# Staging the gate and up weights of a sparse feed-forward in eight buffers of their own

## The chip, the cores and the metric

One NeuronCore of one Trainium2 chip runs the whole program; the other seven have nothing to do. The metric is the device time of one execution in microseconds (us), as the median of several runs. The engines of the core are called PE (TensorE), DVE (VectorE), ACT (ScalarE), POOL (GpSimd) and SP (SyncE). SP does nothing here but issue DMA transfers from HBM into the on-chip memory, in the order in which its program lists them.

## The reference

The program is a small perceiver: 64 latent tokens (2 x 32, width 512) and 1024 context tokens (2 x 512, width 512) go through two layers. All arithmetic is in float32.

```python
x = x + L0_xattn(layernorm(x), ctx)   # 32 heads, 8 key/value heads, head size 128, biases
x = x + L0_attn(layernorm(x))         # the sparse feed-forward, below
x = x + L0_ffn(layernorm(x))          # w12 (1024x512), silu(x1) * x2, w3 (512x512)
x = x + L1_xattn(layernorm(x), ctx)   # cross-attention with rms-normed q and k
x = x + L1_attn(layernorm(x))         # causal attention over the 32 latents, rope
x = x + L1_ffn(...)                   # ternary weights, gelu
```

The sparse feed-forward, whose weights the change stages elsewhere, has I = 1376 hidden units:

```python
s = silu(x @ w_gate.T)                # w_gate, w_up: 1376 x 512; w_down: 512 x 1376
_, idx = top_k(-abs(s), 688)          # the half of each row with the smallest magnitude
s[rows, idx] = 0
out = (s * (x @ w_up.T)) @ w_down.T
```

## The kernel before

The cross-attention of a layer runs in four pairs of key/value heads (`NP = 4`). For each pair, PE computes queries, keys and values (each key and value product in three passes of a split float format, line 520), and runs four units of scores, softmax, transposed probabilities and outputs. The work of the next pair fills the gaps between the units. It is dealt out by `bank_plan` (line 81), which sets one order for everything that takes one of the three PSUM banks `bankA`. PE executes that order strictly.

In the last pair of layer 0 there is no next pair. The gaps are filled by 22 weight tiles instead: 11 of `w_gate` ("wg", t = 0 to 10) and 11 of `w_up` ("wu"), each 128 rows of 512 floats (256 KB; the last of each kind 96 rows). PE transposes such a tile in four 128-column pieces (`weight_tile`, line 603, recorded at lines 612 and 614). ACT or DVE copies the result into `gT` (in `kv`) or `uT` (in `late`). The gaps take 3, 4, 4, 4 and 3 tiles, and the last 4 follow at the end. Then the residual is normed and the gate and up products run (line 780). While DVE searches the threshold of the top-k by bisection (lines 1413 to 1431), PE works on keys and values of layer 1 and transposes the 11 `w_down` tiles ("wd"), the 8 of `w12` and the 4 of `w3`. Behind the search stand the masked product (1441 to 1446), the transposes of its result (791), and the down product (800).

All those tiles pass through eight staging buffers, `stage` (line 200), which are `wq_sb`, the query weight buffer, cut in eight. `stage_order` (line 328) is the one list of 45 tiles (wg, wu, wd, w12, w3), and tile i takes buffer i mod 8. `load_stage` (line 384) makes SP wait, before it issues tile i, until PE has transposed tile i - 8 (line 388). The first eight wait for the last query product of layer 0, ("Q", 0, 3), which frees `wq_sb`. PE waits on the semaphore `d_st` of the buffer before it transposes (line 607).

SP issues in program order and stands at each wait. The order around the last pair is on lines 414 to 430: the last query weights, eight staged tiles, `wo_sb` for the third pair, the weights `wk_in` and `wv_in` of layer 1's first pair, `wo_sb` for the fourth pair (2 MB; it waits for `w_done`, that is until PE has used the third pair's, line 380), then the other 14 gate and up tiles and eight of `w_down`, `wk_in` and `wv_in` again, and so on.

`kv` has three slots. Layer 0 uses two of them; `gT` lies over the first and a part of the third. `late` holds `uT`, later the transposed `w_down` and `w3`.

Of the kernel before, what the change touches and what calls it, by code (L numbers as in the profile page):

```python
# [32 lines left out]
P = 128  # L33
B, L, D = 2, 32, 512
T = B * L
S = 512
KT = D // P
NH, NKV, HD = 32, 8, 128
G = NH // NKV
NP = NKV // 2  # L40
I1 = 1376
IT = -(-I1 // P)
# [9 lines left out]
STG = 8  # L52
# [103 lines left out]
def perceiver(nc, cst, at, x, ctx_4096, L0_xattn_Wq, L0_xattn_bq, L0_xattn_Wkv, L0_xattn_bkv, L0_xattn_Wo,  # L156
# [3 lines left out]
    order, loops, fills = bank_plan()  # L160
# [3 lines left out]
    with ExitStack() as stack:  # L164
# [6 lines left out]
        def sem(name):  # L171
            return stack.enter_context(nc.semaphore(name))
# [16 lines left out]
        ident, ones = const("ident"), const("ones").broadcast_to([P, P])  # L189
# [7 lines left out]
        PAIR = 4 * KLEN + 8 * 2 * HD  # L197
        kv = sb("kv", [P, 3 * PAIR])
        late = sb("late", [P, IT * D + 4 * D])
        stage = wq_sb[:, :, :].rearrange("p k n -> p (k n)").rearrange("p (s n) -> p s n", s=STG)  # L200
# [84 lines left out]
        d_ctx = [sem(f"d_ctx{i}") for i in range(8)]  # L285
        d_wq0 = [sem(f"d_wq0_{k}") for k in range(KT)]
        d_wk, d_wv, d_wq, d_wo, d_late, d_out = [sem(n) for n in ("d_wk", "d_wv", "d_wq", "d_wo", "d_late", "d_out")]
        d_st = [sem(f"d_st{i}") for i in range(STG)]

        a_full = sem("a_full")  # L290
# [24 lines left out]
        def full(eng, name):  # L315

            eng.wait_ge(a_full, use[name] + 1)
# [7 lines left out]
            return a_free[use[name] % NA]  # L325


        stage_order = [n for n in order if n[0] in ("wg", "wu", "wd", "w12", "w3")]
        staged = {n: i for i, n in enumerate(stage_order)}

        def tile_rows(t):
            return min(P, I1 - t * P)
# [14 lines left out]
        def _(sp):  # L347
            def load_kv(n, parts="kv"):
                layer, p = n
                i = load_at[n]  # L350
                if i:

                    prev = kv_loads[i - 1]
                    if prev[0] == "lat":
                        full(sp, ("LN", 1, prev[1]))
                    else:
                        sp.wait_ge(lo_done, 2 * (splits.index(prev) + 1))
                        sp.wait_ge(hi_done, 2 * (splits.index(prev) + 1))
                c = slice(2 * HD * p, 2 * HD * (p + 1))
                if layer == 0:  # L360
                    wk, wv = L0_xattn_Wkv[:, c], L0_xattn_Wkv[:, NKV * HD + 2 * HD * p:NKV * HD + 2 * HD * (p + 1)]
                else:
                    wk, wv = L1_xattn_Wk[:, c], L1_xattn_Wv[:, c]
                if "k" in parts:
                    sp.dma_start(wk_in[:, :, :], wk.rearrange("(k p) n -> p k n", p=P)).then_inc(d_wk, 16)
                if "v" in parts:
                    sp.dma_start(wv_in[:, :, :], wv.rearrange("(k p) n -> p k n", p=P)).then_inc(d_wv, 16)
# [6 lines left out]
            def load_wo(layer, p):  # L374
                if (layer, p) == (0, 0):
                    full(sp, ("ctx", 7))
                elif p == 0:
                    sp.wait_ge(h_done, 1)
                else:
                    sp.wait_ge(w_done, layer * (NP + 2) + p)  # L380
                sp.dma_start(wo_sb[:, :, :], WO[layer][8 * HD * p:8 * HD * (p + 1), :]
                             .rearrange("(h p) n -> p h n", p=P)).then_inc(d_wo, 16)

            def load_stage(n):
                i = staged[n]
                kind, t = n

                full(sp, stage_order[i - STG] if i >= STG else ("Q", 0, NP - 1))
                dst = stage[:, i % STG, :]
                if kind == "wd":  # L390
                    r = tile_rows(t)
                    dst = dst.rearrange("p (a n) -> p a n", a=4)[:, :, 0:r]
                    src = L0_attn_w_down[:, t * P:t * P + r].rearrange("(a p) n -> p a n", p=P)
                else:
                    w = {"wg": L0_attn_w_gate, "wu": L0_attn_w_up, "w12": L0_ffn_w12, "w3": L0_ffn_w3}[kind]
                    r = tile_rows(t) if kind in ("wg", "wu") else P
                    dst, src = dst[0:r, :], w[t * P:t * P + r, :]
                sp.dma_start(dst, src).then_inc(d_st[i % STG], 16)

            for t, d in enumerate(d_ctx):  # L400
                r = (t % 4) * P
# [10 lines left out]
            load_wo(0, 1)  # L412
            load_kv((0, 3))
            load_wq(0, 3)
            for n in stage_order[:STG]:
                load_stage(n)
            load_wo(0, 2)
            load_kv((1, 0))
            load_wo(0, 3)
            for n in stage_order[STG:2 * IT + STG]:  # L420
                load_stage(n)
            load_kv((1, 1))
            for n in stage_order[2 * IT + STG:3 * IT + STG]:
                load_stage(n)
            load_kv((1, 2))
            for n in stage_order[3 * IT + STG:]:
                load_stage(n)
            load_wq(1, 0)
            load_kv(("lat", 0))
# [21 lines left out]
        def _(pe):  # L451
# [151 lines left out]
            def weight_tile(name):  # L603

                kind, t = name
                i = staged[name]
                pe.wait_ge(d_st[i % STG], 16 * (i // STG + 1))
                r = P if kind in ("w12", "w3") else tile_rows(t)
                a = take(name)
                for k in range(KT):  # L610
                    if kind == "wd":
                        mm = pe.transpose(a[0:r, k * P:(k + 1) * P], stage[:, i % STG, k * P:k * P + r], ident)
                    else:
                        mm = pe.transpose(a[:, k * P:k * P + r], stage[0:r, i % STG, k * P:(k + 1) * P],  # L614
                                          ident[0:r, 0:r])
                mm.then_inc(a_full, 1)

# [139 lines left out]
            a = take(("rows",))  # L757
# [15 lines left out]
            for w, dst, s, names in ((gT, bankS, gate_done, "wg"), (uT, bankTO, up_done, "wu")):  # L773
                emptied(pe, (names, IT - 2))
                emptied(pe, (names, IT - 1))
                for c in range(2):
                    for k in range(KT):
                        for h in range(2):
                            o = h * HALF + c * CW
                            mm = pe.matmul(dst[h * T:(h + 1) * T, c, 0:CW], xT[:, k, :], w[:, k, o:o + CW],  # L780
                                           start=(k == 0), stop=(k == KT - 1))
# [5 lines left out]
            for n, ts in enumerate((range(8), range(8, IT))):  # L787
                a = take(("sT", n))
                for t in ts:
                    r = tile_rows(t)  # L790
                    mm = pe.transpose(a[0:r, (t % 8) * T:(t % 8 + 1) * T], gs[:, t * P:t * P + r], ident[0:T, 0:T])  # L791
# [6 lines left out]
            for t in range(IT):  # L798
                r, half = tile_rows(t), t % 2
                mm = pe.matmul(bankW[half * T:(half + 1) * T, :], sT[0:r, t, :], dT[0:r, t, :],  # L800
                               start=(t < 2), stop=(t >= IT - 2))
# [9 lines left out]
            for k in range(KT):  # L811
                for h in range(2):
                    mm = pe.matmul(bankS[h * T:(h + 1) * T, 0, :], xT[:, k, :], w12T[:, k, h * 512:(h + 1) * 512],
                                   start=False, stop=(k == KT - 1))
# [10 lines left out]
            for k in range(KT):  # L825
                half = k % 2
                mm = pe.matmul(bankW[half * T:(half + 1) * T, :], xT[:, k, :], w3T[:, k, :],
                               start=(k == 1), stop=(k >= 2))
# [14 lines left out]
            a = take(("aQ",))  # L843
# [5 lines left out]
            for k in range(KT):  # L849
                mm = pe.matmul(a[:, 256:512], xTT[:, k, :], aWkv[:, k, :], start=(k == 0), stop=(k == KT - 1))  # L850
# [745 lines left out]
```

## Time and profile before

| | |
|---|---|
| median of 3 runs | 497.71 us (496.02 to 498.12) |
| span of the profiled execution | 494.6 us, 7397 instructions |
| so around the span, against the runs | 1.4 to 3.5 us, 3.1 at the median |
| PE busy | 441.7 us (89%) |
| DVE busy | 233.4 us (47%) |
| ACT busy | 175.3 us (35%) |
| POOL busy | 78.9 us (16%) |
| DMA | 64.37 MB, mean 130 GB/s |
| chain that ended last | PE 67%, DVE 22%, DMA 4%, ACT 2% |

The profile is one execution, taken by the hardware profiler. The span runs from its first to its last instruction. Busy times are sums over an execution whose stages have different limits, so they don't say what a stage waits for; the chain of waits does. It is followed back from the last instruction, at each step to what released it. A line of the timeline gives start, duration, engine, source line, operation, destination and sources, and in brackets how long the engine was idle before and what ended that. The granted clock of PE is 1.00 at 2.4 GHz and 0.50 at 1.2 GHz.

### The profile page before, as it was taken

To read this page: it belongs to the slowest core of one execution; us is meant where nothing else is said; L and a number is where in the kernel's file an instruction comes from. 1 tells how busy PE (TensorE), PEld (TensorE's weight loads), DVE (VectorE), ACT (ScalarE), POOL (GpSimd) and SP (SyncE) were. 2 spreads that over 40 slices of the span, in tenths; PEclk is the share of its full clock that TensorE was granted. 3 is DMA by queue.
4 is the path that set the end of the run, shared out by engine and by line. 5 is a ranking of instruction groups with operands and counts; after the bars stand their busy time and mean duration, and the time that the engine had idled before them with its cause. 6 is when DMAs were issued, how large, how long until landed. Compare 5 with 4: busy or idle time off the path is not lost.

```text
span 494.6 us, 7397 instructions
## 1 busy us (share of the span) xinstructions
PE 441.7 (89%) x2856; PEld 331.2 (67%) x2856; DVE 233.4 (47%) x496; ACT 175.3 (35%) x517; POOL 78.9 (16%) x89
## 2 busy tenths in 40 slices
PE   6999999999999799999991039999999999999984
PEld 5596894795796676799990016577656866865652
DVE  4213232233133442899999962133542443643555
ACT  3312412322322434557672002136436326343020
POOL 4311011011012002214032001030133004000001
PEclk9999999999999899999997558999999999999998
DMA  8953302900930983045306000595646513040000
GB/s 302 365 204 114 142 1 85 342 2 1 313 112 5 340 250 119 3 122 154 125 6 235 14 2 0 172 357 195 234 121 225 188 52 119 2 170 1 0 1 11
DMA packets 40290, 64.37 MB, mean 130 GB/s; under 512 B 2398, under 2 KB 20990, under 8 KB 40256
## 3 DMA queue, kind: packets, MB, share of 16 engines
q1 hardware_dynamic: 39776, 63.64, 37.4%
q8 instruction: 23, 0.38, 0.3%
q10 hardware_dynamic: 224, 0.23, 0.2%
q14 instruction: 11, 0.09, 0.1%
q0 software_dynamic: 256, 0.04, 0.0%
HBM read 63.77 MB, written 0.13 MB: 129 GB/s over the span
## 4 chain that ended last, share of the span: by engine, by line
PE 67%; DVE 22%; DMA 4%; ACT 2%; issue 2%; SPq 1%; POOL 1%; POOLq 0%; DVEq 0%
PE bankA L520 28%; PE bankTO L697 6%; PE bankW L714 6%; DVE work L1428 5%; PE bankA L500 5%; DVE work L1414 5%; PE bankS L668 5%; PE bankTO L677 3%; DMA wq_sb<-in_L_attn_w_gate 2%; DMA wq_sb<-in_L_xattn_Wq 2%; DVE small L1416 2%; PE bankW L800 2%; PE bankA L614 2%; PE bankA L565 1%; PE bankTO L701 1%
## 5 line engine op out<-in xcount | busy, mean ns | idle before, releaser
L520 PE MATMUL bankA<-wv_hi,ctx_hi 128*128 128x256 f32 x256 | 74.7, 292 | 0.0
L520 PE MATMUL bankA<-wv_hi,ctx_lo 128*128 128x256 f32 x256 | 72.4, 283 | 0.0
L520 PE MATMUL bankA<-wv_lo,ctx_hi 128*128 128x256 f32 x256 | 72.4, 283 | 0.0
L520 PEld LDWEIGHTS bankA<-wv_hi,ctx_hi 128*128 128x128 f32 x256 | 49.0, 192 | 3.1 <-issue 2.6
L520 PEld LDWEIGHTS bankA<-wv_lo,ctx_hi 128*128 128x128 f32 x256 | 49.1, 192 | 0.6 <-issue 0.5
L520 PEld LDWEIGHTS bankA<-wv_hi,ctx_lo 128*128 128x128 f32 x256 | 49.0, 192 | 0.0
L946 ACT ACTIVATE knat<-bankA 128x128 f32<-128x128 f32 x64 | 16.9, 288 | 66.6 <-PE bankA L520 66.6
L1202 DVE COPY kv<-bankA 128x512 f32<-128x512 f32 (+1 forms) x22 | 14.8, 678 | 50.7 <-PE bankA L520 45.6
L520 PE MATMUL bankA<-wk_hi,ctx_hi 128*128 128x256 f32 x128 | 37.1, 290 | 0.0
L697 PE MATMUL bankTO<-work,kv 128*128 128x128 f32 x256 | 35.7, 283 | 1.0 <-ACT work L1018 0.8
L520 PE MATMUL bankA<-wk_lo,ctx_hi 128*128 128x256 f32 x128 | 36.2, 283 | 0.0
L520 PE MATMUL bankA<-wk_hi,ctx_lo 128*128 128x256 f32 x128 | 36.2, 283 | 0.0
L1129 POOL TENSOR_TENSOR wk_lo<-wk_in,wk_hi 128x1024 fp32r<-128x1024 f32 x8 | 19.0, 2374 | 104.5 <-ACT wk_hi L933 104.5
L697 PEld LDWEIGHTS bankTO<-work,kv 128*128 128x128 f32 x256 | 32.0, 195 | 4.9 <-issue 2.8
L1006 ACT ACTIVATE work<-bankS,small 128x512 f32<-128x512 f32 x32 | 21.9, 686 | 31.8 <-DVE small L1304 22.1
L668 PE MATMUL bankS<-kv,work 128*128 128x512 f32 x64 | 31.8, 599 | 0.0
L1018 ACT ACTIVATE work<-bankTO 128x512 f32<-128x512 f32 x32 | 19.1, 597 | 34.8 <-PE bankTO L677 34.6
L922 ACT ACTIVATE kv<-bankA 128x512 f32<-128x512 f32 (+1 forms) x39 | 22.7, 599 | 23.4 <-PE bankA L520 12.1
L500 PE MATMUL bankA<-wq_sb,xT 128*64 128x512 f32 x128 | 29.8, 599 | 1.1 <-issue 0.6
L714 PE MATMUL bankW<-wo_sb,work 128*64 128x512 f32 x128 | 29.7, 600 | 0.0
L791 PE MATMUL bankA<-csts,work 64*128 64x64 f32 (+1 forms) x11 | 1.4, 316 | 30.0 <-DVE work L1446 30.0
L520 PE MATMUL bankA<-ctx_hi,wk_hi 128*128 128x512 f32 x64 | 28.0, 437 | 0.0
(229 smaller groups left out, 868.0 us busy)
## 6 DMA issues: line engine op xcount, KB each, us to landing
wo_sb<-in_L_xattn_Wo SPq DMA_DIRECT2D x8, 2048.0 KB, 9.0
wq_sb<-in_L_xattn_Wq SPq DMA_DIRECT2D x7, 2048.0 KB, 8.8
wk_in<-in_L_xattn_Wk SPq DMA_DIRECT2D x8, 512.0 KB, 7.3
wv_in<-in_L_xattn_Wv SPq DMA_DIRECT2D x8, 512.0 KB, 8.2
wq_sb<-in_L_ffn_w SPq DMA_DIRECT2D x12, 256.0 KB, 3.6
wq_sb<-in_L_attn_w_gate SPq DMA_DIRECT2D x10, 256.0 KB, 5.4
wq_sb<-in_L_attn_w_up SPq DMA_DIRECT2D x10, 256.0 KB, 6.1
wq_sb<-in_L_attn_w_down SPq DMA_DIRECT2D x10, 256.0 KB, 4.1
```

The lines of the kernel that those rows point to most:

```text
L500: mm = pe.matmul(a[h * T:(h + 1) * T, :], xT[:, k, :], wq_sb[:, k, h * 512:(h + 1) * 512], start=(k == 0), stop=(k == KT - 1))
L520: mm = pe.matmul(dst, st(a, k), mv(b, k), start=(k == 0 and n == 0), stop=(k == KT - 1 and n == 2))
L668: mm = pe.matmul(bankS[:, n % 2, :], q, kT_of(slot)[:, j, b, 0:S], start=True, stop=True)
L697: mm = pe.matmul(o, v_of(slot)[:, 4 * b + k, c], PT[:, n % 2, k, :], start=(k == 0), stop=(k == 3 and not layer))
L714: mm = pe.matmul(bankW[half * T:(half + 1) * T, :], oT[:, h, :], wo_sb[:, h, :], start=first, stop=last)
L922: act.activation(dst, src, ACT.Copy).then_inc(empties(name), 1)
L946: q = act.activation(dst[0:rows, h * HD:(h + 1) * HD], bank(name)[0:rows, h * HD:(h + 1) * HD], ACT.Square, accum_out=sm(64 + 4 * (m % 4) ...
L1006: e = act.activation(Pr[:, r, 0:S], bankS[:, r, :], ACT.Exp, bias=sm(8 * r), accum_out=sm(8 * r + 1))
L1018: act.activation(PT[:, r, :, :], bankT.rearrange("p (k g) -> p k g", k=4), ACT.Copy)\
L1129: pool.tensor_tensor(lo[:, :, :], src[:, :, :], hi[:, :, :].bitcast(F32), ALU.subtract)\
L1414: link(dve.tensor_scalar(junk, hi16, cand, 0.0, ALU.is_lt, ALU.add, accum_out=cnt))
L1428: link(dve.tensor_scalar(junk, lo16, low, 0.0, ALU.is_gt, ALU.add, accum_out=cnt))
```

## The change

The staged tiles fall into two lists. `early` holds the 22 gate and up tiles, and passes through eight new places: five in the free end of `kv`'s third slot, three in the part of `late` behind `uT`. They have semaphores of their own, `d_gu`. The first eight of them wait for nothing. `stage_order` keeps `w_down`, `w12` and `w3` and the eight buffers in `wq_sb`; its first eight tiles wait for the last query product. In SP's program, early tiles 8 to 13 and the first eight `w_down` tiles now stand ahead of `wo_sb` for the fourth pair, and early tiles 14 to 21 behind it.

```diff
--- before.py
+++ after.py
@@ -285,6 +285,7 @@
         d_ctx = [sem(f"d_ctx{i}") for i in range(8)]
         d_wq0 = [sem(f"d_wq0_{k}") for k in range(KT)]
         d_wk, d_wv, d_wq, d_wo, d_late, d_out = [sem(n) for n in ("d_wk", "d_wv", "d_wq", "d_wo", "d_late", "d_out")]
+        d_gu = [sem(f"d_gu{i}") for i in range(STG)]
         d_st = [sem(f"d_st{i}") for i in range(STG)]
 
         a_full = sem("a_full")
@@ -325,8 +326,21 @@
             return a_free[use[name] % NA]
 
 
-        stage_order = [n for n in order if n[0] in ("wg", "wu", "wd", "w12", "w3")]
-        staged = {n: i for i, n in enumerate(stage_order)}
+        early = [n for n in order if n[0] in ("wg", "wu")]
+        stage_order = [n for n in order if n[0] in ("wd", "w12", "w3")]
+        staged = {n: i for names in (early, stage_order) for i, n in enumerate(names)}
+
+        def stage_of(n):
+
+            i = staged[n] % STG
+            if n[0] not in ("wg", "wu"):
+                return stage[:, i, :]
+            if i < 5:
+                return kv[:, PAIR + KT * I1 + i * D:PAIR + KT * I1 + (i + 1) * D]
+            return late[:, KT * I1 + (i - 5) * D:KT * I1 + (i - 4) * D]
+
+        def staged_sem(n):
+            return (d_gu if n[0] in ("wg", "wu") else d_st)[staged[n] % STG]
 
         def tile_rows(t):
             return min(P, I1 - t * P)
@@ -385,8 +399,12 @@
                 i = staged[n]
                 kind, t = n
 
-                full(sp, stage_order[i - STG] if i >= STG else ("Q", 0, NP - 1))
-                dst = stage[:, i % STG, :]
+                if kind in ("wg", "wu"):
+                    if i >= STG:
+                        full(sp, early[i - STG])
+                else:
+                    full(sp, stage_order[i - STG] if i >= STG else ("Q", 0, NP - 1))
+                dst = stage_of(n)
                 if kind == "wd":
                     r = tile_rows(t)
                     dst = dst.rearrange("p (a n) -> p a n", a=4)[:, :, 0:r]
@@ -395,7 +413,7 @@
                     w = {"wg": L0_attn_w_gate, "wu": L0_attn_w_up, "w12": L0_ffn_w12, "w3": L0_ffn_w3}[kind]
                     r = tile_rows(t) if kind in ("wg", "wu") else P
                     dst, src = dst[0:r, :], w[t * P:t * P + r, :]
-                sp.dma_start(dst, src).then_inc(d_st[i % STG], 16)
+                sp.dma_start(dst, src).then_inc(staged_sem(n), 16)
 
             for t, d in enumerate(d_ctx):
                 r = (t % 4) * P
@@ -412,18 +430,22 @@
             load_wo(0, 1)
             load_kv((0, 3))
             load_wq(0, 3)
-            for n in stage_order[:STG]:
+            for n in early[:STG]:
                 load_stage(n)
             load_wo(0, 2)
             load_kv((1, 0))
+            for n in early[STG:STG + 6]:
+                load_stage(n)
+            for n in stage_order[:STG]:
+                load_stage(n)
             load_wo(0, 3)
-            for n in stage_order[STG:2 * IT + STG]:
+            for n in early[STG + 6:]:
                 load_stage(n)
             load_kv((1, 1))
-            for n in stage_order[2 * IT + STG:3 * IT + STG]:
+            for n in stage_order[STG:IT + STG]:
                 load_stage(n)
             load_kv((1, 2))
-            for n in stage_order[3 * IT + STG:]:
+            for n in stage_order[IT + STG:]:
                 load_stage(n)
             load_wq(1, 0)
             load_kv(("lat", 0))
@@ -603,15 +625,15 @@
             def weight_tile(name):
 
                 kind, t = name
-                i = staged[name]
-                pe.wait_ge(d_st[i % STG], 16 * (i // STG + 1))
+                src = stage_of(name)
+                pe.wait_ge(staged_sem(name), 16 * (staged[name] // STG + 1))
                 r = P if kind in ("w12", "w3") else tile_rows(t)
                 a = take(name)
                 for k in range(KT):
                     if kind == "wd":
-                        mm = pe.transpose(a[0:r, k * P:(k + 1) * P], stage[:, i % STG, k * P:k * P + r], ident)
+                        mm = pe.transpose(a[0:r, k * P:(k + 1) * P], src[:, k * P:k * P + r], ident)
                     else:
-                        mm = pe.transpose(a[:, k * P:k * P + r], stage[0:r, i % STG, k * P:(k + 1) * P],
+                        mm = pe.transpose(a[:, k * P:k * P + r], src[0:r, k * P:(k + 1) * P],
                                           ident[0:r, 0:r])
                 mm.then_inc(a_full, 1)
```

SP's order in before, from the first staged tile to the first eight `w_down` tiles (`wo_sb` stands there for the third pair and then for the fourth):

```order
L398 DMA wq_sb<-in_L_attn_w_gate 128x512 [waits a_full] x8
L381 DMA wo_sb<-in_L_xattn_Wo 128x8x512 [waits w_done]
L365 DMA wk_in<-in_L_xattn_Wk 128x4x256 [waits hi_done,lo_done]
L367 DMA wv_in<-in_L_xattn_Wv 128x4x256
L381 DMA wo_sb<-in_L_xattn_Wo 128x8x512 [waits w_done]
L398 DMA wq_sb<-in_L_attn_w_gate 128x512 [waits a_full] x2
L398 DMA wq_sb<-in_L_attn_w_gate 96x512 [waits a_full]
L398 DMA wq_sb<-in_L_attn_w_up 128x512 [waits a_full] x10
L398 DMA wq_sb<-in_L_attn_w_up 96x512 [waits a_full]
L398 DMA wq_sb<-in_L_attn_w_down 128x4x128 [waits a_full] x8
```

The same stretch in the changed kernel:

```order
L416 DMA kv<-in_L_attn_w_gate 128x512 x5
L416 DMA late<-in_L_attn_w_gate 128x512 x3
L395 DMA wo_sb<-in_L_xattn_Wo 128x8x512 [waits w_done]
L379 DMA wk_in<-in_L_xattn_Wk 128x4x256 [waits hi_done,lo_done]
L381 DMA wv_in<-in_L_xattn_Wv 128x4x256
L416 DMA kv<-in_L_attn_w_gate 128x512 [waits a_full] x2
L416 DMA kv<-in_L_attn_w_gate 96x512 [waits a_full]
L416 DMA kv<-in_L_attn_w_up 128x512 [waits a_full] x2
L416 DMA late<-in_L_attn_w_up 128x512 [waits a_full]
L416 DMA wq_sb<-in_L_attn_w_down 128x4x128 [waits a_full] x8
L395 DMA wo_sb<-in_L_xattn_Wo 128x8x512 [waits w_done]
L416 DMA late<-in_L_attn_w_up 128x512 [waits a_full] x2
```

The eight `w_down` tiles have moved from behind all gate and up tiles to the place behind the sixth of the later ones, and with them ahead of the fourth pair's `wo_sb`; eight up tiles stand behind both.

PE's order in the fourth gap of the last pair, before (tiles wu 0 to wu 3; each waits for a bank and for its buffer):

```order
L614 MATMUL bankA<-csts,wq_sb 128x128 [waits a_free1,d_st3]
L614 MATMUL bankA<-csts,wq_sb 128x128 x3
L614 MATMUL bankA<-csts,wq_sb 128x128 [waits a_free2,d_st4]
L614 MATMUL bankA<-csts,wq_sb 128x128 x3
L614 MATMUL bankA<-csts,wq_sb 128x128 [waits a_free0,d_st5]
L614 MATMUL bankA<-csts,wq_sb 128x128 x3
L614 MATMUL bankA<-csts,wq_sb 128x128 [waits a_free1,d_st6]
L614 MATMUL bankA<-csts,wq_sb 128x128 x3
```

And in the changed kernel:

```order
L636 MATMUL bankA<-csts,kv 128x128 [waits a_free1,d_gu3]
L636 MATMUL bankA<-csts,kv 128x128 x3
L636 MATMUL bankA<-csts,kv 128x128 [waits a_free2,d_gu4]
L636 MATMUL bankA<-csts,kv 128x128 x3
L636 MATMUL bankA<-csts,late 128x128 [waits a_free0,d_gu5]
L636 MATMUL bankA<-csts,late 128x128 x3
L636 MATMUL bankA<-csts,late 128x128 [waits a_free1,d_gu6]
L636 MATMUL bankA<-csts,late 128x128 x3
```

Nothing has moved on PE. The tiles come from `kv` and `late`, and the semaphores are those of the new places. `d_gu6` is waited for by the early tile 14, which SP issues behind `wo_sb`.

## Rows read from the trace of the kernel before

**Rows 1.** Page: PE's busy tenths in 40 equal slices of the span.

```profile
PE   6999999999999799999991039999999999999984
```

**Rows 2.** Windows: the search; stretch, its length, each engine's busy time, clock, DMA.

```profile
240.00:250.00 10.00, 10.00 (x84) 9.55 (x83) 9.52 (x17) 6.35 (x23) 1.20 (x2) 1.00 0.28 80
...
280.00:290.00 10.00, 0.00 (x0) 0.00 (x0) 9.65 (x12) 0.00 (x0) 0.00 (x0) 0.50 0.00 0
```

**Rows 3.** Chain of waits, last pair of layer 0 on: start, duration, what.

```profile
160.39 9.91 DMA wq_sb<-in_L_attn_w_gate
...
173.58 0.44 PE bankTO L677 x4
174.02 1.89 PE bankA L614 x16
175.91 0.89 PE bankTO L697 x8
...
178.55 1.87 PE bankW L714 x8
...
193.05 4.87 PE bankS L780 x32
```

**Rows 4.** Timeline of PE, 166 to 172: start, duration, instruction, [idle before].

```profile
166.80 0.60 PE L614 MATMUL bankA<-csts,wq_sb 128*128 128x128 f32 x4
169.43 2.67 PE L614 MATMUL bankA<-csts,wq_sb 128*128 128x128 f32 x12 [2.03 <-DMA wq_sb<-in_L_attn_w_gate]
```

**Rows 5.** Timeline of SyncE's queue: start, time to issue, transfer.

```profile
123.91 3.66 SPq L398 DMA_DIRECT2D wq_sb<-in_L_attn_w_gate  x8
...
129.88 2.42 SPq L367 DMA_DIRECT2D wv_in<-in_L_xattn_Wv  x1
159.36 0.37 SPq L381 DMA_DIRECT2D wo_sb<-in_L_xattn_Wo  x1
159.93 2.02 SPq L398 DMA_DIRECT2D wq_sb<-in_L_attn_w_gate  x3
...
184.59 0.51 SPq L367 DMA_DIRECT2D wv_in<-in_L_xattn_Wv  x1
...
162.54 0.92 SPq L398 DMA_DIRECT2D wq_sb<-in_L_attn_w_up  x2
```

**Rows 6.** Transfers issued near 123.9, 127.3, 159.4 and 159.9: KB, us to landing.

```profile
wq_sb<-in_L_attn_w_gate SPq DMA_DIRECT2D x1, 256.0 KB, 2.6
...
wq_sb<-in_L_attn_w_gate SPq DMA_DIRECT2D x2, 256.0 KB, 5.8
...
wo_sb<-in_L_xattn_Wo SPq DMA_DIRECT2D x1, 2048.0 KB, 9.2
...
wq_sb<-in_L_attn_w_gate SPq DMA_DIRECT2D x1, 256.0 KB, 9.4
```

**Rows 7.** Windows: stretch, length, granted clock, DMA share, GB/s.

```profile
133.00:138.50 5.50, 1.00 1.06 388
...
164.00:168.00 4.00, 1.00 1.04 399
...
178.90:180.60 1.70, 1.00 0.91 261
183.50:185.50 2.00, 1.00 1.11 311
```

**Rows 8.** Windows: stretch, length, PE's busy time, granted clock, DMA share, GB/s.

```profile
166.30:169.70 3.40, 1.37 (x8) 1.00 1.07 362
169.70:173.20 3.50, 3.44 (x19) 0.51 1.07 368
...
293.40:299.50 6.10, 6.04 (x16) 0.50 0.01 3
```

**Rows 9.** Timeline of PE: its first matmuls behind the search.

```profile
291.06 1.43 PE L791 MATMUL bankA<-csts,work 64*128 64x64 f32 x11 [29.99 <-DVE work L1446]
```

## Prediction

> **What bounds the kernel now.** I read the slices of the page first. TensorE (PE) is at 9 tenths in nearly every slice of 12.4 us. It dips to 7 in the 14th (from 161 us) and falls to 1, 0 and 3 in the 22nd to 24th (260 to 297 us) [rows 1]. The windows say what runs in that hole: VectorE (DVE) is busy 9.5 us of 240 to 250 and 9.7 us of 280 to 290, and PE fully in the first and not at all in the second [rows 2]. So the kernel has three stretches. PE bounds layer 0 up to the gate matmuls at 193 us. DVE's search bounds from there to 291 us. PE bounds most of the rest. The chain of waits joins them in one line: the gate matmuls start at 193.05, the search follows, and PE takes over again at 291.06, after 29.99 us without work that DVE ended [rows 3, 9]. Whatever moves the end of layer 0 moves the search, and the end with it.
>
> The chain of the last pair of layer 0 then shows the only long step that is no engine's work: 9.91 us of DMA from 160.39, a gate tile that ends its wait at 170.30 [rows 3]. Call the 22 staged tiles E0 to E21, E0 to E10 the gate ("wg") and E11 to E21 the up tiles ("wu"). PE transposes E0 to E2, E3 to E6, E7 to E10, E11 to E14, E15 to E17 and E18 to E21 in six groups between the score, probability and output steps, strictly in this order. The timeline shows E7 alone at 166.80 and then the 2.03 us wait on the DMA of a gate tile before 169.43, where E8 starts [rows 4].
>
> Why E8 is late stands in SyncE's own rows. At 159.36 it issues the 2048 KB load of wo_sb, at 159.93 E8's [rows 5]. The first lands 9.2 us after its issue (168.5), the second 9.4 (169.4), while E0, issued into an empty queue, landed in 2.6 us [rows 6]. So one queue serves its transfers in the order of issue, and E8 pays for the 2 MB ahead of it. That is the wait to watch.
>
> **The change part by part.**
>
> *Own buffers for E0 to E7.* They need no longer wait for the last query matmul, and are issued right behind the load of the last query weights, instead of at 123.91 [rows 5]. Before, the last of them is issued by 123.91 + 3.66 = 127.6 and lands 5.8 us later, at 133.4 [rows 5, 6], 26 us ahead of E0's transpose, which starts in about the moment of the fourth pair's wo_sb load, 159.36. More slack is worth nothing. The loads of wo_sb and wk_in behind them also go some us earlier; nobody waits for those either. The transposes read kv and late instead of wq_sb, same count and shape: nothing.
>
> *E8 to E13 go ahead of wo_sb.* Each waits for the tile eight before it. E8 to E10 are issued as E0 to E2 are done, about 159.9 to 160.8, and land by 163.7. E11 to E13 keep the issue times that the trace has for them, 162.54, 162.98 and about 163.4, for they wait for E3 to E5 as before [rows 5]. E11 lands at 162.54 + 2.6 = 165.1, and E12 and E13 a transfer each later: 0.262 MB at 388 GB/s is 0.7 us, so E13 is there at 166.5 [rows 6, 7]. Then E8 need not wait. It follows E7 at 167.2, E10 ends at 168.6, outputs and transposes of probabilities take 0.89 + 0.44 [rows 3], and E11 starts at 169.9, against 174.02 before. Up to here PE is 4.1 us ahead.
>
> *Eight w_down tiles now stand ahead of wo_sb, and both ahead of E14.* This is the part that decides. Before, each w_down load took a buffer that a gate or up tile had left and stood behind all of them. Now the eight own wq_sb, whose only condition (last query matmul, 123.9) is long fulfilled. They are issued in one run right behind E13, then wo_sb, then E14. So between E13 and E14 the queue carries 8 x 0.262 = 2.1 MB of w_down and 2.1 MB of wo_sb. Rates, from stretches in which the DMA engines had no gap, or nearly none [rows 7, 8]:
> - wo_sb: 388 GB/s while such a load was in flight (133 to 138.5), 399 and 362 in other stretches of 2 KB rows (164 to 168, 166.3 to 169.7). I take 388: 5.4 us, bounds 5.3 and 5.8.
> - w_down: its rows are 128 floats, 512 B. 311 GB/s from 183.5 to 185.5, when only w_down was moving. I take that, the nearest row: 6.7 us. Bounds: 388 as for long rows, 5.4 us; 261 (178.9 to 180.6, last up tiles and first w_down, not quite full), 8.0 us.
> - E14 itself: 0.7 us.
> E14 lands at 166.5 + 6.7 + 5.4 + 0.7 = 179.3 us, bounds 177.9 and 181.0. The Trainium skill ("DMA: Bandwidth & Descriptors", Specifications) puts the smallest transfer for full line rate at 512 B; by that w_down would move at 388 too and E14 would land 1.3 us earlier. The trace doesn't agree, with 311 against 388, and I go by the row.
>
> SyncE issues these loads in time for that. A wv_in load, which has as many rows as a w_down tile (512), takes 0.51 us to issue at 184.59 and 2.42 at 129.88, behind 3 MB of others [rows 5]. I read that as SyncE held until the queue has room. It delays an issue, but keeps the queue full.
>
> PE, meanwhile, has done E11 to E13 by 171.2 and stands still until 179.3, in the middle of the group. Before, E14 started at 174.02 + 12/16 of 1.89 = 175.4 [rows 3]. **+3.9 us**, bounds +2.4 and +5.6. The tiles behind don't add to it: E15 to E21 stand next to each other in the queue, 0.7 us each, the last by 184, and PE reaches E18 only after E14 + 6.0 us of other work.
>
> *The clock.* In before, the stretch 166.3 to 169.7 had PE busy 1.37 us, and the next 3.5 us were granted 0.51, the lower level of 1.2 GHz [rows 8]. A stop of 8 us will do that at least as surely. After the long stop for the search PE worked 6.1 us at 0.50 before 2.4 GHz came back [rows 8]. Work at the lower level takes twice as long, so 3.4 us of it lose 1.7 and 6.1 us lose 3.0. I take **+2.0 us**, nearer to the row of the same stage. The cold stretch of before (169.7 to 173.2) is no offset, as it lies ahead of the 175.4 from which I count.
>
> *wo_sb for the last pair* lands at 178.6, and its first use is behind E17: hidden. If E14 were not late it would be the next thing late: before, its first use was at 178.55.
>
> *Behind layer 0.* The loads of wk_in and wv_in for the second pair are issued some us earlier, and w_down tiles 0 to 7 are in place early. Both serve the stretch in which DVE bounds and PE then idles [rows 9], so no gain. The stop's end shifts with the search; the 6.1 cold us after it may come out shorter or longer by a lucky or unlucky moment of the clock's return (up to 1.3 either way), mean nothing.
>
> Sum: 3.9 + 2.0 = +5.9 us. The profiled span of 494.6 becomes 500.5. The median of the runs, 497.71, lies 3.1 above that span, and 5.9 on top gives **503.6 us**. Low ends together: 2.4 + 1.7 = +4.1, 501.8. High ends: 5.6 + 3.0 = +8.6, 506.3.
>
> **The rivals.**
>
> *A. The queue wait moves, but is short and the clock stays up.* E14 at its low bound, +2.4, no cold stretch: 500.1. For it: the rates of long rows have been reached in this stage (399), and one stop is little evidence on the clock. Against it: the only like stop in the trace, shorter, was followed by a cold stretch. 10 in 100.
>
> *B. The wait goes and nothing takes its place: faster.* If the 4.2 MB did not stand in E14's way, PE would go on at 171.2 with what it did from 175.4: -4.2 us, 493.5. This needs E14 to overtake. The Trainium skill ("DMA: Bandwidth & Descriptors", Queues, rings and completion order) says that completion is not first in, first out for one issuing engine, which would permit it. It pays only if E14 lands before 175.4, 8.9 us behind E13, so past at least 1.2 of the 4.2 MB at 350 GB/s; the whole 4.2 us need it there by 171.2. Against it: in this trace E8, issued 0.57 us behind wo_sb, landed 0.9 behind it, and so for the wk_in and wv_in loads behind wo_sb at 128 us. 7 in 100, with all else that would be faster.
>
> *C. Slower still.* w_down at 261 GB/s or less, and SyncE so long held by eight loads of 512 short rows each that E14's issue comes late; with a second cold stretch: +8.6 and more, 506.3 to 508. For it: the 2.42 us of one issue [rows 5]. Against it: that hold keeps the queue full, so it costs only if it ends after the last byte ahead. 12 in 100.
>
> *D. The change does in effect nothing,* as E0 to E7 were never late and E14 lands about when it was used before: 497.7. It needs 4.2 MB in 9 us, 467 GB/s; the fastest stretch here ran at 399. 3 in 100.
>
> **How the numbers follow.** Main case 68, A 10, B 7, C 12, D 3. 0.5% is 2.5 us, about what can be told from no change here: below 495.2 is faster, above 500.2 slower. Faster: B, 7. Same: D and half of A, 8. Slower: 85. The range takes in the main case's own 501.8 to 506.3 and reaches down to A and up into C: 499.5 to 506.8.
>
> **What would show it.** In the profile after: the 2.03 us wait before E8 is gone; a new one of 7 to 9 us stands before a transpose with "late" as its source (E14), ended by a DMA of in_L_attn_w_up, near 179; the lower clock is granted around 175 to 183; the gate matmuls start at 199 instead of 193.05; the search keeps its length. If the wait stands before E14 but PE resumes by 176, the rates taken for w_down and wo_sb are wrong. If wo_sb lands ahead of w_down, or E14 ahead of either, the queue is not served in order. If the gate matmuls are at 199 and the time hasn't moved, something behind the search gave it back.

## The result and the profile after

The changed kernel takes 504.66 us in the median (504.28 to 506.02), the kernel before in the same comparison 497.56. The ratio is 1.016, with a 95% interval of 1.013 to 1.018. On another chip it was 504.32 against 496.85, a ratio of 1.015 (1.013 to 1.017). The change makes the kernel slower, by 7.1 us in the first comparison and 7.5 in the second. 503.6 was forecast.

The page after, PE's busy tenths and the granted clock by slices of 12.6 us:

```profile
PE   6999999999999659999994019999999999999984
...
PEclk9999999999999959999998558999999999999998
```

The dip in the last pair of layer 0, a single 7 before [rows 1], is now a 6 and a 5, and the clock falls in the second of them. The busy time of PE has not changed, 441.6 us against 441.7, though a matmul at the lower clock counts with its longer time: PE also worked slowly before, 3.5 us in this stage and 6.1 behind the search [rows 8], against 5.2 and 4.0 now. In sum the loss is idle time, 61.1 us of the span against 52.9.

The chain of waits of after, over the same stretch as [rows 3] (start, duration, what):

```profile
171.50 10.36 DMA late<-in_L_attn_w_up
181.91 1.11 PE bankA L636 x4
183.02 1.71 PE bankTO L719 x8
184.73 0.85 PE bankTO L699 x4
185.58 2.12 PE bankA L636 x12
187.70 1.87 PE bankW L736 x8
...
202.20 4.87 PE bankS L802 x32
```

The 9.91 us of a gate tile's DMA are gone [rows 3], and 10.36 us of an up tile's stand there, 11 us later. The four matmuls at 181.91 are E14, the first tile behind the two 2 MB blocks. PE's timeline has the wait itself, and E8, which was late before [rows 4], without one (brackets: idle before, and what ended it):

```profile
167.36 0.60 PE L636 MATMUL bankA<-csts,late 128*128 128x128 f32 x4
167.79 1.04 PE L636 MATMUL bankA<-csts,kv 128*128 128x128 f32 x8
...
181.91 1.11 PE L636 MATMUL bankA<-csts,late 128*128 128x128 f32 x4 [9.13 <-DMA late<-in_L_attn_w_up]
```

E8 and E9 are the eight matmuls from kv at 167.79, right behind E7. SyncE's queue (start, time to issue, transfer):

```profile
160.50 1.29 SPq L416 DMA_DIRECT2D kv<-in_L_attn_w_gate  x3
163.10 0.82 SPq L416 DMA_DIRECT2D kv<-in_L_attn_w_up  x2
163.98 0.42 SPq L416 DMA_DIRECT2D late<-in_L_attn_w_up  x1
164.44 6.20 SPq L416 DMA_DIRECT2D wq_sb<-in_L_attn_w_down  x8
170.68 0.78 SPq L395 DMA_DIRECT2D wo_sb<-in_L_xattn_Wo  x1
171.50 2.83 SPq L416 DMA_DIRECT2D late<-in_L_attn_w_up  x2
```

And what the transfers issued at 163.98 (E13), 170.68 (wo_sb) and 171.50 (E14) took to land, in us, at the end of each line:

```profile
late<-in_L_attn_w_up SPq DMA_DIRECT2D x1, 256.0 KB, 4.2
...
wo_sb<-in_L_xattn_Wo SPq DMA_DIRECT2D x1, 2048.0 KB, 10.5
...
late<-in_L_attn_w_up SPq DMA_DIRECT2D x1, 256.0 KB, 10.4
```

E13 lands at 168.2, wo_sb at 181.2, E14 at 181.9: in the order of issue. Windows give the rates of the two blocks (stretch, length, granted clock, DMA share, GB/s):

```profile
168.00:173.00 5.00, 1.00 1.18 307
175.60:181.00 5.40, 0.62 1.05 390
```

w_down moves at 307 GB/s, wo_sb at 390. wo_sb's 2.1 MB are 5.4 us, so it began at about 175.8, and w_down had taken the 7.6 us between 168.2 and that.

PE's clock (stretch, length, PE busy, granted clock, DMA share, GB/s):

```profile
172.80:176.90 4.10, 0.00 (x0) 1.00 1.07 341
176.90:181.90 5.00, 0.00 (x0) 0.50 1.05 388
181.90:187.10 5.20, 5.19 (x25) 0.50 1.08 323
187.10:190.50 3.40, 3.40 (x22) 1.00 0.49 160
...
302.60:306.60 4.00, 4.00 (x10) 0.50 0.02 4
```

It falls 4 us into the stop, and PE works its first 5.2 us after it at 1.2 GHz.

The account of the two profiles, between marks that both have. E0 starts at 159.25 before and 159.81 after:

```profile
159.25 1.53 PE L614 MATMUL bankA<-csts,wq_sb 128*128 128x128 f32 x12
```

```profile
159.81 1.53 PE L636 MATMUL bankA<-csts,kv 128*128 128x128 f32 x12
```

The loss is complete at the gate matmuls, and a small part comes back behind the search:

| stretch | before | after | difference |
|---|---|---|---|
| start to E0 | 159.25 | 159.81 | +0.6 |
| E0 to E14 | 16.1 | 22.1 | +6.0 |
| E14 to the gate matmuls | 17.7 | 20.3 | +2.6 |
| gate matmuls to the down product | 100.4 | 100.4 | 0 |
| down product to the end | 201.1 | 200.1 | -1.0 |
| span | 494.6 | 502.7 | +8.1 |

The first line is noise of the start: the twelve profiles of this study have E0 between 159.1 and 159.8, whatever the kernel. The last line is the clock's: PE works 6.1 us of the down product at 0.50 before [rows 8] and 4.0 us of it after, and half of the difference is 1.0. The lines add up to 8.2 because each is rounded.

### The profile page after: what moved, and what is told of

The parts are those of the page before. It is cut to its first block, busy times and chain, and to the rows that moved or that the text cites. A ratio compares the mean times of both kernels' runs of the same rounds, so it can differ in the third digit from the quotient of the medians.

```text
span 502.7 us, 7397 instructions
## 1 busy us (share of the span) xinstructions
PE 441.6 (88%) x2856; PEld 331.7 (66%) x2856; DVE 233.1 (46%) x496; ACT 175.3 (35%) x517; POOL 78.9 (16%) x89
## 4 chain that ended last, share of the span: by engine, by line
PE 67%; DVE 23%; DMA 4%; ACT 2%; issue 2%; SPq 1%; POOL 1%; POOLq 0%; DVEq 0%
PE bankA L542 27%; PE bankTO L719 6%; PE bankW L736 6%; DVE work L1450 5%; PE bankS L690 5%; PE bankA L522 5%; DVE work L1436 5%; PE bankTO L699 3%; DMA late<-in_L_attn_w_up 2%; DMA wq_sb<-in_L_xattn_Wq 2%; DVE small L1438 2%; PE bankA L636 2%; PE bankW L822 1%; PE bankA L587 1%; PE bankTO L723 1%
## 5 line engine op out<-in xcount | busy, mean ns | idle before, releaser
L1143 POOL TENSOR_TENSOR small<-small 64x1 f32<-64x1 f32 x6 | 3.5, 585 | 157.3 <-DVE small L1230 157.3
```

## Experiments

Each kernel ran beside the kernel before on its chip; times are medians, and E0 to E14 comes from each kernel's profile.

| kernel | us | ratio to before (95%) | E0 to E14 |
|---|---|---|---|
| changed kernel | 504.66 | 1.016 (1.013 to 1.018) | 22.1 |
| buffers alone | 497.39 | 1.001 (0.999 to 1.003) | 17.4 |
| w_down behind E21 | 498.2 | 1.003 (1.002 to 1.005) | 16.6 |
| wo_sb ahead of w_down | 505.26 | 1.019 (1.016 to 1.021) | 23.6 |
| four of w_down ahead | 501.48 | 1.010 (1.007 to 1.014) | 18.4 |
| PE kept busy in the wait | 502.44 | 1.013 (1.011 to 1.015) | 22.8 |
| 2 KB rows | 503.59 | 1.014 (1.010 to 1.018) | 21.8 |
| sixteen buffers | 492.99 | 0.993 (0.991 to 0.996) | 13.1 |

**The buffers without the new order.**

```diff
-            for n in early[STG:STG + 6]:
-                load_stage(n)
-            for n in stage_order[:STG]:
-                load_stage(n)
             load_wo(0, 3)
-            for n in early[STG + 6:]:
+            for n in early[STG:] + stage_order[:STG]:
                 load_stage(n)
```

> The new buffers alone: the changed kernel with the fourth pair's wo_sb issued ahead of tiles E8 to E13 again, and all of w_down behind E21, which is the order of the kernel before. Theory 1 (the time went into what stands in the queue ahead of E14): same as before, 497.5 us, within 1; the wait is before E8 again, about 2 us, and E14 starts about 16.1 us after E0. Rival (the places themselves cost: transposes that read kv and late, or the early loads): stays near 504.7.

497.39 us, the same as before. The wait is ahead of E8 again, on PE's timeline:

```profile
171.15 0.66 PE L632 MATMUL bankA<-csts,kv 128*128 128x128 f32 x4 [3.24 <-DMA kv<-in_L_attn_w_gate]
```

The places and the early loads cost nothing and bring nothing that the interval shows. The loss is the order. (The wait was 1.2 us longer in this profile than in that of before.)

**w_down back behind E21.**

```diff
-            for n in stage_order[:STG]:
-                load_stage(n)
             load_wo(0, 3)
-            for n in early[STG + 6:]:
+            for n in early[STG + 6:] + stage_order[:STG]:
                 load_stage(n)
```

> The changed kernel with one move undone: the eight w_down tiles go back behind E21, while E8 to E13 stay ahead of wo_sb. Theory 1: only wo_sb's 2 MB (5.4 us) stands between E13 and E14. E14 lands about 14.4 us after E0's transpose begins instead of 22.1, PE waits about 2 us for it, and the kernel is 1.7 us faster than before, 495.8 us; with a cold stretch of its own, 497.4. Rival (any transfer of 2 MB ahead of E14 is enough for the loss, or wo_sb issued late is what hurts): 501 or more.

The rival fell: without w_down ahead, the loss is gone but for 0.3% (0.2 to 0.5). But the gain didn't come either. PE waited 3.59 us for E14, not 2, and E14 was there 16.6 us after E0, not 14.4:

```profile
175.71 0.66 PE L634 MATMUL bankA<-csts,late 128*128 128x128 f32 x4 [3.59 <-DMA late<-in_L_attn_w_up]
```

wo_sb was issued at 163.77 and landed 10.8 us later, at 174.6, though E13 ahead of it was in at about 167. The windows show why (length, clock, DMA share, GB/s):

```profile
166.00:167.00 1.00, 1.00 0.93 223
167.00:168.00 1.00, 1.00 0.84 145
168.00:169.00 1.00, 1.00 0.95 324
```

The queue has work and moves little for two microseconds. I read that as a wo_sb load that is slow to start. Before, it landed 9.2 us after its issue with nothing ahead [rows 6], and its bytes are 5.4 us at 388 GB/s: 3.8 us besides them. The same reckoning for a tile of 0.7 us that lands in 2.6 leaves 1.9. Behind a long backlog this is hidden, behind three tiles it isn't. I had reckoned with 5.4 us alone. What makes the start slow no run shows.

**wo_sb ahead of w_down, both ahead of E14.**

```diff
+            load_wo(0, 3)
-            for n in stage_order[:STG]:
-                load_stage(n)
-            load_wo(0, 3)
-            for n in early[STG + 6:]:
+            for n in stage_order[:STG] + early[STG + 6:]:
                 load_stage(n)
```

> The changed kernel with wo_sb ahead of the eight w_down tiles, both still ahead of E14. Theory 1 (bytes ahead of E14 in one queue, in whatever order): E14 lands at the same moment, 504.7 us, within 1. Rival (the late issue of wo_sb at 170.7 is what PE pays for): about 497 to 499.

505.26 us: wo_sb is issued 6.3 us earlier (164.35 instead of 170.68), and it helps nobody. So the late wo_sb was not what PE paid for. E14 came 1.5 us later still. The windows show the slow start of wo_sb again, now with little ahead of it: 205 and 184 GB/s in the two microseconds from 167. SyncE's row is of use here:

```profile
164.83 13.40 SPq L416 DMA_DIRECT2D wq_sb<-in_L_attn_w_down  x8
178.27 1.54 SPq L416 DMA_DIRECT2D late<-in_L_attn_w_up  x2
```

SyncE stood 13.4 us in eight issues that take 4 when there is room, and issued E14 only at 178.27. It landed 5 us later at 183.3 (PE's matmuls on it begin at 183.32). SyncE issued E14 6.8 us later than in the changed kernel, and E14 was there only 1.5 us later. In the changed kernel it had been issued 10.4 us before it landed, here 5.0: both times it stood in the queue for long. The hold follows from the full queue and is not itself the price.

**Half the dose.** Four of w_down ahead of wo_sb, four behind E21.

```diff
-            for n in early[STG:STG + 6]:
-                load_stage(n)
-            for n in stage_order[:STG]:
+            for n in early[STG:STG + 6] + stage_order[:4]:
                 load_stage(n)
             load_wo(0, 3)
-            for n in early[STG + 6:]:
+            for n in early[STG + 6:] + stage_order[4:STG]:
                 load_stage(n)
```

> The changed kernel with four of the eight w_down tiles ahead of wo_sb and E14, the other four behind E21. Theory 1: half of the 7.6 us that the eight took in the queue goes: E14 starts 3.8 us earlier, 500.9 us, within 1. Rival (SyncE's hold at a full queue, not the bytes, makes E14 late): with 2000 rows fewer in the queue the hold goes altogether and it falls to 497 to 498.

```profile
178.06 1.11 PE L634 MATMUL bankA<-csts,late 128*128 128x128 f32 x4 [5.41 <-DMA late<-in_L_attn_w_up]
```

501.48 us, and in the profile, of the shortest of four executions (499.87), E14 is 18.4 us after E0, 3.7 earlier than with eight: 0.9 us for each of these four tiles. The first four cost less. With none ahead E14 was 16.6 us after E0, so they add only 1.8. That fits the hole in the queue: with none ahead the slow start of wo_sb stood open, with four ahead it is covered, and the windows of this run have 308 and 292 GB/s from 166 to 168, where the other had 223 and 145. SyncE held here too (0.89 us for wo_sb's issue, 2.84 for the next two), but it had issued E14 at 167.39, 10 us before it landed. The rival, that the hold makes E14 late, fell.

**The clock by itself.** PE works without use while it waits.

```diff
-                pe.wait_ge(staged_sem(name), 16 * (staged[name] // STG + 1))
                 r = P if kind in ("w12", "w3") else tile_rows(t)
                 a = take(name)
+                if name == early[14]:
+                    for _ in range(34):
+                        pe.matmul(a[:, :], ctx_hi[:, 0, 0:P], ctx_hi[:, 0, 0:S], start=True, stop=True)
+                pe.wait_ge(staged_sem(name), 16 * (staged[name] // STG + 1))
```

> The changed kernel with 34 matmuls of 512 columns without use (7.3 us at 2.4 GHz) ahead of PE's wait for E14, in the bank that E14's transposes then overwrite. The wait for the DMA stays. Theory 1 with the clock's part: PE is granted 2.4 GHz throughout, E14 starts at the same moment, and the 2.7 us that the stretch from E14 to the gate matmuls took beyond that of before are gone: 502.0 us. Rival (the lower clock costs nothing here, the evacuations bound that stretch): 504.7.

```profile
171.96 8.00 PE L633 MATMUL bankA<-ctx_hi 128*128 128x512 f32 x34
182.08 0.66 PE L639 MATMUL bankA<-csts,late 128*128 128x128 f32 x4 [2.12 <-DMA late<-in_L_attn_w_up]
...
199.81 4.85 PE L805 MATMUL bankS<-kv,xT 128*64 128x344 f32 x32 [0.52 <-DVE xT L1227]
```

E14 is as late as ever, but its four transposes take 0.66 us instead of 1.11, and from it to the gate matmuls it is 17.7 us, as before, not 20.3. The time is 2.2 us under the changed kernel's in another comparison; no execution of this one was over 502.75 us, none of the changed kernel under 503.54. The clock's part is 2.6 us in the profile, shown by taking the slow stretch away and little else (E14 came 0.7 us later).

The 2.6 us are not a fixed price. From E14 to the gate matmuls it was 20.3 us in both profiles of the changed kernel, behind waits of 9.1 and 8.8 us, but 19.3 with wo_sb ahead, behind 10.6 us, and also 19.3 with four of w_down ahead, behind 5.4 us. Those two worked only 3.3 to 3.4 us at the lower clock, and paid 1.6 us. With w_down behind E21, where PE waited 3.6 and 3.3 us, the granted clock stayed at 1.00 and the stretch took 17.8 us.

**The length of the rows.** The eight w_down loads, of 512 B rows, become loads of the same size with rows of 2 KB. The numbers in them are rows of w_up, so the down product is another. The rows also lie elsewhere in HBM: a row of a w_down tile is a piece of a row of 5504 B, and a tile has 512 of them, while a w_up tile is 128 rows in one piece.

```diff
-                if kind == "wd":
+                if kind == "wd" and t < STG:
+                    src = L0_attn_w_up[t * P:(t + 1) * P, :]
+                elif kind == "wd":
```

> The changed kernel with the first eight w_down loads replaced by loads of the same size whose rows are 2 KB instead of 512 B (rows of w_up, so the down product uses other numbers). Order and bytes are the same. Theory 1 with the row length's part: the eight take 5.4 us instead of 7.6, E14 starts 2.2 us earlier, 502.5 us. Rival (512 B rows already move at the full rate, as the Trainium skill's page DMA: Bandwidth & Descriptors has it in its specifications, and the queue is slow there for another reason): 504.7.

503.59 us, with E14 only 0.3 us earlier in its profile and an interval that overlaps the changed kernel's. 2.2 us were expected. Both ran again side by side on one chip:

> The changed kernel once more, beside the next one on the same chip, since the run with 2 KB rows landed E14 only 0.3 us earlier after E0 (21.8 against 22.1) where 2.2 was expected, and its interval overlaps that of the changed kernel. Theory 1: 504.5 us, E14 22.1 us after E0, a w_down tile every 0.90 us in the queue.

> The eight w_down loads with 2 KB rows again (rows of w_up in their place). Theory 1 (row length counts: a tile took 0.66 us there against 0.90, and a chance delay of one of the 16 engines hid it in that one profile): clearly under the changed kernel of the same call, 502.3 us. Rival (the sixteenth engine, which comes last, is bound by something else than row length): within 1 us of it, 503.5 to 504.5, and again the last engine 2 us or more behind the first.

504.32 and 502.82 us, and E14 21.8 and 20.3 us after E0: 1.5 us by either measure, with ratios of 1.015 (1.013 to 1.017) and 1.013 (1.010 to 1.015), whose edges still touch. The rates of the blocks, first the changed kernel's, are clearer:

```profile
168.00:173.00 5.00, 1.00 1.15 304
```

```profile
169.50:173.00 3.50, 1.00 1.03 387
```

304 GB/s with 512 B rows, 387 with 2 KB rows, same bytes, same place in the program. The rule of the Trainium skill that I had weighed ("DMA: Bandwidth & Descriptors", Specifications, full rate from 512 B on) does not hold for these HBM loads. Whether it is the length of the rows, their number or their place in HBM, this edit doesn't separate. 2.1 MB at 304 against 387 GB/s are 6.9 us against 5.4, and 1.5 us is what came out.

Why the first profile showed 0.3 can be read from the kept traces, which have sixteen landing marks for each load, one for each DMA engine. The w_down tiles land every 0.90 and 0.88 us in the two profiles of the changed kernel, their 2 KB stand-ins every 0.66 and 0.67. The first mark of E14 stands 20.5 and 20.4 us after E0 with 512 B rows, 19.3 and 19.2 with 2 KB rows, so a gain of 1.2 us is there in both pairs. But PE waits for the last mark, and in the first 2 KB profile that came at 181.39 when fifteen were in by 180.40. In the second the two stand at 179.77 and 179.23. One late engine had hidden most of the gain.

**Sixteen buffers.** E0 to E7 go early into the new places, E8 to E15 into wq_sb at 124 us as E0 to E7 did before, E16 to E21 behind wo_sb into the new places, and w_down behind all of them.

```diff
-        early = [n for n in order if n[0] in ("wg", "wu")]
-        stage_order = [n for n in order if n[0] in ("wd", "w12", "w3")]
+        gate_up = [n for n in order if n[0] in ("wg", "wu")]
+        early = gate_up[:STG] + gate_up[2 * STG:]
+        stage_order = gate_up[STG:2 * STG] + [n for n in order if n[0] in ("wd", "w12", "w3")]
...
-            for n in early[:STG]:
+            for n in early[:STG] + stage_order[:STG]:
                 load_stage(n)
             load_wo(0, 2)
             load_kv((1, 0))
...
             load_wo(0, 3)
-            for n in early[STG + 6:]:
+            for n in early[STG:] + stage_order[STG:2 * STG]:
                 load_stage(n)
```

> A version meant to beat both: both sets of buffers serve the gate and up tiles. E0 to E7 are loaded early into the new places, E8 to E15 at 124 us into wq_sb, E16 to E21 into the new places behind wo_sb, and all of w_down behind them. Theory 1: sixteen tiles are there before the first is wanted, E16 lands by 169.4, long before its use, and no wait for a DMA is left in the last pair: E14 starts at 171.2 to 171.8 instead of 175.4, 493.5 us. Rival (ACT's and DVE's copies or the clock bound the pair, and the DMA wait of before was covered): 497.

492.99 us, 3.6 under the kernel before beside it (496.56), and 11.3 to 11.7 under the changed kernel of other comparisons. PE's timeline from E7 to the end of the group of E11 to E14:

```profile
166.78 0.60 PE L633 MATMUL bankA<-csts,late 128*128 128x128 f32 x4
167.22 1.04 PE L633 MATMUL bankA<-csts,wq_sb 128*128 128x128 f32 x8
169.01 0.52 PE L633 MATMUL bankA<-csts,wq_sb 96*128 96x96 f32 x4 [0.76 <-DVE kv L1221]
169.40 1.13 PE L716 MATMUL bankTO<-work,kv 128*128 128x128 f32 x8
170.36 0.60 PE L696 MATMUL bankTO<-csts,work 128*128 128x128 f32 x4
170.80 2.06 PE L633 MATMUL bankA<-csts,wq_sb 128*128 128x128 f32 x16
```

No wait for a DMA is left in the pair. What is left there are two waits of 0.76 us for DVE's copies, the one shown and one at 164.12. E14 starts at 172.3, the fourth tile of the last group shown, and the gate matmuls at 190.0 instead of 193.05. This is what the new places can be used for.

**The kernel with w_down behind E21, once more.** Its ten executions lay between 495.77 and 500.05, and the profile was of the fastest.

> The kernel with w_down behind E21 again, for a second profile: its first was of the fastest of ten executions (495.77 of 495.77 to 500.05 us). If a cold stretch of the clock behind the wait before E14 makes the others slower, this profile, if its execution takes 497.5 or more, has a stretch at the lower clock near 173 to 180 us. Rival (the spread comes from elsewhere): none there.

This one took 495.93 us and has no cold stretch in the pair either, E14 at 16.3 us. It was again one of the short executions, so it says nothing of the long ones. Both profiled executions are about 1 us under the median of before, the median of the ten is 1.6 above it. Whether a colder clock behind the wait of 3.3 to 3.6 us makes the others longer stays open.

## Why the prediction came out as it did

- *The wait before E8 goes, E8 to E10 follow E7.* Held: 167.79 for E8, 167.2 forecast plus 0.6 of a later start.
- *Own buffers, early loads, other sources: nothing.* Held, shown by the kernel with the buffers alone.
- *One queue in the order of issue; 4.2 MB between E13 and E14.* Held, by the landings, by the half dose, and by the swap of the two blocks, which saved nothing. Rival B, that E14 overtakes, and D fell. The sentence of the Trainium skill that completion needn't be first in, first out ("DMA: Bandwidth & Descriptors", Queues, rings and completion order) showed no effect between whole transfers here.
- *E0 to E14, +3.9 us forecast, +6.0 measured.* This step missed on size, above its upper bound of 5.6, and in two places. E13 was to be there at 166.5, which is 167.1 with the later start, and came at 168.2. E11 had been put down as issued into an empty queue, like E0 at 124 us. But it was issued at 163.10, and E10, which was to be in by 163.7 (164.3 with the later start), landed at 164.8, so E11 stood behind it. E11 took 3.4 us instead of 2.6, and E13 4.2; no run was made for what slowed them. And w_down took 7.6 us where 6.7 were reckoned from 311 GB/s, inside its bounds of 5.4 to 8.0; wo_sb and E14 took 6.1 as forecast. The landing marks divide it otherwise. From E13 to E14 it is 13.5 us by each load's first mark and 13.7 by its last, against 12.8 forecast, so a late engine makes up 0.2 of it at most. By the first marks w_down took 7.2 us, a tile every 0.9, and wo_sb 5.65. Why that is slower than the window's 307 GB/s stays open.
- *The clock, +2.0 us forecast, +2.6 measured*, within the bounds of 1.7 and 3.0, and shown by itself. The reading was right that the stop makes PE cold; the value sat too near the row with the shorter cold stretch. 5.2 us at half speed lose 2.6. Two other kernels paid 1.6 for their stops, so the value between was a fair guess and not a reading of one price.
- *Behind the search, nothing on average.* In the profile 1.0 us came back through the clock's return in the down product, one draw of the up to 1.3 us either way that was named. That it came on this side is luck.
- *The sum.* +5.9 us forecast, +8.1 in the profiles and +7.1 between the medians. The range held it. The steps that missed both erred to the low side, and the last one paid a part of that back. The other microsecond is the profile of before. Every later profile lies 1.8 to 2.0 us under the time of its own execution, so 494.6 belongs to one of about 496.4, 1.1 under the median of 497.56. The forecast added its terms to the median, so this did not touch it, but the 8.1 between the profiles is that much too large. The number came within 1.1 us of the time with one step 2.1 us too low.

Of the rivals, C came nearest in its price, and a part of it held, as w_down was slower than reckoned. Its other part did not: the swap experiment shows that SyncE's long hold is a sign of a full queue and costs little.

## What to carry to other kernels

More buffers help only with the loads that stand next in the queue. Before a load loses its wait, list what is then issued ahead of the first transfer that is still needed in time, and add up its bytes: here freeing w_down put 2.1 MB that nobody wanted for 40 us in front of an up tile that was wanted eight us after the first of them was issued. A stop of PE costs its length and then, when the clock falls in it, some us at half speed: here 1.6 to 2.6 us on top of stops of 5.4 to 10.6 us. And give new buffers to what comes next in use, not to what happens to be free of conditions: the same eight places with the loads in order of use made the kernel 0.7% faster than before.

## What the hardware showed that I had not expected

- A load is as late as its slowest engine. The DMA carries instruction fetches besides the kernel's loads. Ten of the twelve profiles have one that starts between 172.0 and 174.6 us, the one with four of w_down ahead at 168.8 and the second with 2 KB rows at 168.5. In the profile of after, for 172 to 176 us:

```profile
q8 instruction: 1, 0.02, 1.8%
```

  1.8% of 16 engines over 4 us is 1.15 us of one engine. The landing marks show what it does: the fetch began at 172.79, the sixth w_down tile has its fifteenth mark at 173.50 and its last at 173.51, and the seventh at 174.31 and 175.15. In both profiles with the earlier fetch the last mark falls back with the fourth tile instead, at 171.6 and 171.0. The marks don't name their engine, so that the late one is the engine of the fetch is my reading. It need not reach PE: in the profile of after E14's last mark is only 0.12 us behind the fifteenth, in the first with 2 KB rows 0.99.
- A 2 MB load of 1024 rows took 3.8 us from issue to landing besides its bytes at rate, a 256 KB tile of 128 rows 1.9. It shows as a hole in the queue when the backlog ahead is shorter than that: 223 and 145 GB/s for two microseconds.
- The w_down loads, of 512 B rows, moved at 304 to 307 GB/s, loads of 2 KB rows at 387 to 390, both from HBM with the queue full.
